# Two token units instead of four in the norm stage, half of the Wq casts on GpSimd, and the next tile's tokens quantized inside the feed-forward loop

### What does this kernel compute?

```python
xn   = layernorm(x)                                   # x: (4, 4096, 1024)
# attention: kv_latent = xn @ Wkv_down.T (rank 64); 8 heads of 256 in chunks of 2048 positions
attn = softmax((xn @ Wq.T) @ (kv_latent @ Wk_up.T).T / 16) @ (kv_latent @ Wv_up.T) @ Wo.T
# feed forward: every operand is rounded to FP4 in blocks of 16 (scale = blockmax / 6)
h    = silu(fq(xn) @ fq(w_gate).T) * (fq(xn) @ fq(w_up).T)
ffn  = fq(h) @ fq(w_down).T
out  = x + attn + ffn
```

### What does the change do?

Two of the four token units leave the norm stage. Iteration i of the feed forward (1 to 14) now quantizes tile i+1 instead of i+3, and the transposed read of the tile's tokens is issued right after the put of `h(i, 0)` instead of after that of `h(i-1, 2)`. Casts 4 to 7 of Wq go from ACT to POOL. The loads, the jobs and the order of the norms on DVE are rearranged. The last half tile is stored by SP instead of POOL. ACT's list of jobs has lost C4 to C7, since it follows `JOBS`.

```diff
-ORD = [0, 2, 4, 6, 1, 3, 5, 7, 8, 9, 10, 11, 12, 13, 14, 15]
+ORD = [0, 2, 1, 3, 4, 5, 6, 7, 8, 9, 10, 11, 12, 13, 14, 15]
...
-LOADS = [("x", 0), ("x", 1), ("w", 0), ("w", 1), ("x", 2), ("x", 3), ("w", 2), ("w", 3), ("w", 4), ("w", 5),
-         ("x", 4), ("x", 5), ("w", 6), ("w", 7)] + [("x", p) for p in range(6, 16)]
+LOADS = [("x", 0), ("x", 1), ("w", 0), ("w", 1), ("x", 2), ("x", 3), ("w", 2), ("w", 3), ("x", 4), ("x", 5),
+         ("w", 4), ("w", 5), ("x", 6), ("x", 7), ("w", 6), ("w", 7)] + [("x", p) for p in range(8, 16)]
...
-JOBS = """T0 T1 K0 C0 C1 W0 T2 Q00 T3 K1 Q01 C2 C3 W1 C4 C5 Q10 Q11 W2 Q20 Q21 T4 T5 K2 C6 Q02 C7 Q12 Q22 W3
-          T6 Q30 T7 Q31 T8 K3 Q03 T9 Q32 Q13 T10 K4 Q23 T11 Q33 T12 K5 T13 T14 K6 K7 T15 K8""".split()
+JOBS = """T0 T1 K0 C0 C1 W0 Q00 T2 T3 K1 Q01 C2 C3 W1 Q10 Q11 T4 T5 K2 W2 Q02 Q20 Q12 Q21 T6 Q22 T7 W3 K3 Q03
+          T8 Q30 Q13 T9 Q31 Q23 T10 K4 Q32 T11 Q33 T12 K5 T13 T14 K6 K7 T15 K8""".split()
...
-UNITS = [("x", t, 0, D) for t in ORD[:4]]
+UNITS = [("x", t, 0, D) for t in ORD[:2]]
...
 for _i in range(16):
-    if _i >= 1 and _i + 3 < 16:
-        UNITS.append(("x", ORD[_i + 3], 0, D))
+    if _i >= 1 and _i + 1 < 16:
+        UNITS.append(("x", ORD[_i + 1], 0, D))
     UNITS += [("h", _i, c0, cl) for c0, cl in HGR]
... SP, feed forward
                 put(k)
-                if kind == "h" and c0 == HGR[2][0] and i + 2 < 16:
-                    e.wait_ge(s_gu, 6 * (i + 1))
-                    load_xqT(i + 2)
+                if kind == "h" and c0 == 0 and 1 <= i < 15:
+                    e.wait_ge(s_gu, 6 * i)
+                    load_xqT(i + 1)
+            e.wait_ge(s_out, 17)
+            e.dma_start(out=o_out[...last half tile...], in_=xo[1][:, 512:1024]).then_inc(d_sl, 16)
+            e.wait_ge(d_sl, 16)
... POOL, norm stage
+            def cast(h):
+                m = LOAD_OF[("w", h)]
+                e.wait_ge(d_x[m % 7], 16 * (m // 7 + 1))
+                e.wait_ge(s_main, mains_before(f"W{h // 2 - 1}") + 2)
+                e.tensor_scalar(out=Wq_b[:, 2 * (h % 2):2 * (h % 2) + 2, :], in0=xr[m % 7][:, :, :], scalar1=1.0,
+                                scalar2=1.0, op0=ALU.mult, op1=ALU.mult).then_inc(s_cast, 1)
...
             for p in range(15):
...
+                if p in (5, 7):
+                    cast(p - 1)
+                    cast(p)
... DVE, norm stage
             token_unit(1)
             query_norms(0)
-            token_unit(2)
+            pair(4)
+            pair(5)
             key_norms(1)
-            pair(4)
+            pair(6)
             query_norms(1)
-            pair(5)
+            pair(7)
+            key_norms(2)
+            pair(8)
             query_norms(2)
-            token_unit(3)
-            pair(6)
-            key_norms(2)
-            pair(7)
+            pair(9)
             query_norms(3)
...
```

More of the change, by code:

```diff
@@ L45 @@
 KLAST = [0, 1, 2, 3, 4, 5, 6, 8]
-QGROUPS = [["Q00"], ["Q01", "Q10"], ["Q11", "Q20"], ["Q21", "Q02", "Q12"], ["Q22", "Q30"], ["Q31", "Q03"],
-           ["Q32", "Q13", "Q23"], ["Q33"]]
+QGROUPS = [["Q00"], ["Q01", "Q10"], ["Q11", "Q02", "Q20"], ["Q12", "Q21"], ["Q22", "Q03", "Q30"],
+           ["Q13", "Q31", "Q23"], ["Q32"], ["Q33"]]
 QGROUP_OF = {q: g for g, qs in enumerate(QGROUPS) for q in qs}
-UNITS = [("x", t, 0, D) for t in ORD[:4]]
+UNITS = [("x", t, 0, D) for t in ORD[:2]]
 KA = len(UNITS)
@@ L220, in build_program @@
     d_x = sems("d_x", 7)
-    d_xl = sem("d_xl")
+    d_xl, d_sl = sem("d_xl"), sem("d_sl")
     d_latn = sems("d_latn", 8)
@@ L288, in load @@
             def load(k):
-                e.wait_ge(s_q, k - 2)
+                if k > 2:
+                    e.wait_ge(s_q, k - 2)
                 e.dma_start(out=win[k % 3][:, 0:UNITS[k][3]], in_=unit_rows(k)).then_inc(d_win[k % 3], 16)
@@ L323, in _ @@
                 load_part(m)
-                if m == 0:
+                if m == 1:
                     e.dma_start(out=win[1][:, :], in_=WkvT2).then_inc(d_wkv, 16)
                     e.dma_start(out=win[2][:, :], in_=Wku).then_inc(d_wku, 16)
-                if m == 10:
+                if m == 13:
                     put(0)
-                if m == 11:
+                if m == 15:
                     put(1)
                     lat_transpose(0)
-                if m == 15:
-                    put(2)
+                if m == 18:
                     lat_transpose(1)
-                if m == 17:
-                    put(3)
-                if m == 20:
+                if m == 21:
                     lat_transpose(2)
+            e.wait_ge(s_wcast, 2)
             for k in range(KA, KA + 3):
@@ L362, in _ @@
                 put(k)
-                if kind == "h" and c0 == HGR[2][0] and i + 2 < 16:
-                    e.wait_ge(s_gu, 6 * (i + 1))
-                    load_xqT(i + 2)
+                if kind == "h" and c0 == 0 and 1 <= i < 15:
+                    e.wait_ge(s_gu, 6 * i)
+                    load_xqT(i + 1)
+            e.wait_ge(s_out, 17)
+            e.dma_start(out=o_out[ORD[15] * 128:(ORD[15] + 1) * 128, 512:1024], in_=xo[1][:, 512:1024]).then_inc(d_sl, 16)
+            e.wait_ge(d_sl, 16)
         @blk.gpsimd
@@ L419, in _ @@
                 if p < KA:
[L420 to L423, removed]
+                    if p == 1:
+                        e.wait_ge(s_wcast, 1)
                     normal(p, xr[LOAD_OF[("x", p)] % 7][:, 0, :])
+                if p in (5, 7):
+                    cast(p - 1)
+                    cast(p)
             for t in (30, 31):
@@ L514, in _ @@
             store(14)
[L515 to L518, removed]
+            e.wait_ge(s_out, 16)
+            e.dma_start(out=o_out[ORD[15] * 128:(ORD[15] + 1) * 128, 0:512], in_=xo[1][:, 0:512]).then_inc(d_st[1], 16)
             e.wait_ge(d_st[0], 128)
-            e.wait_ge(d_st[1], 144)
+            e.wait_ge(d_st[1], 128)
         @blk.tensor
@@ L941, in _ @@
             query_norms(0)
-            token_unit(2)
+            pair(4)
+            pair(5)
             key_norms(1)
-            pair(4)
+            pair(6)
             query_norms(1)
-            pair(5)
+            pair(7)
+            key_norms(2)
+            pair(8)
             query_norms(2)
-            token_unit(3)
-            pair(6)
-            key_norms(2)
-            pair(7)
+            pair(9)
             query_norms(3)
-            pair(8)
-            pair(9)
-            query_norms(4)
             pair(10)
@@ L958, in _ @@
             pair(11)
+            query_norms(4)
+            pair(12)
             query_norms(5)
-            pair(12)
+            pair(13)
             key_norms(4)
-            pair(13)
+            pair(14)
             query_norms(6)
-            pair(14)
-            query_norms(7)
-            key_norms(5)
             v.wait_ge(*pair_landed(15))
@@ L973, in _ @@
             statistics(16, 15, (1,))
+            key_norms(5)
+            query_norms(7)
             key_norms(6)
```

### What did one profiled run look like?

The page is one execution under the profiler, slowest core; times in us unless marked ns, Lnnn a source line. Parts: engine busy times, 40 slices in busy tenths (PEclk is TensorE's granted clock), DMA queues, the critical chain, the costliest instruction groups (busy, mean ns, idle before and its releaser), DMA issues.

```text
span 1161.9 us, 19300 instructions; the slowest of 8 cores (1157.1 to 1161.9 us)
## 1 busy us (share of the span) xinstructions
PE 1061.0 (91%) x6083; PEld 416.3 (36%) x6083; DVE 957.3 (82%) x1150; ACT 710.1 (61%) x774; POOL 396.2 (34%) x372
## 2 busy tenths in 40 slices
PE   2589799999999999999999979999999999999996
PEld 1344222222222222222222334444444444444442
DVE  5877659999999999988989877888988888887663
ACT  2668699999999999999999622222122222222220
POOL 4337513333333233333333233333333333322222
PEclk9789799999999999999999989999999999999999
DMA  9877494444554555555545442333344344433223
GB/s 282 277 227 225 63 180 119 119 105 97 119 115 103 116 116 119 122 88 106 102 112 112 65 98 60 90 91 95 81 98 92 98 98 98 93 74 72 55 61 98
DMA packets 162435, 131.83 MB, mean 113 GB/s; under 512 B 140704, under 2 KB 140832, under 8 KB 158880
## 3 DMA queue, kind: packets, MB, share of 16 engines
q1 hardware_dynamic: 153408, 104.97, 38.9%
q0 software_dynamic: 8928, 25.63, 9.0%
HBM read 88.76 MB, written 12.71 MB: 87 GB/s over the span
## 4 chain that ended last, share of the span: by engine, by line
PE 65%; DVE 15%; issue 10%; DMA 4%; POOL 4%; ACT 2%; DVEq 0%; SPq 0%; POOLq 0%; ACTq 0%
PE ps L669 13%; PE ps L672 13%; PE ps L642 12%; PE ps L691 11%; PE ps L611 9%; DVE win L865 4%; DVE Mb L868 3%; PE ps L560 3%; DVE bm L840 3%; PE ps L684 2%; DVE win L854 1%; POOL Mb L465 1%; DMA xr<-x_tok 1%; DMA sums_scr<-sraw 1%; DVE rcp L847 1%
## 5 line engine op out<-in xcount | busy, mean ns | idle before, releaser
L804 ACT ACTIVATE P<-ps,negB 128x1024 bf16<-128x1024 f32 x512 | 515.3, 1305 | 5.1 <-DVE negB L990 3.9
L642 PE MATMUL ps<-P,latN 128*64 128x512 bf16 x2048 | 320.2, 393 | 0.9 <-DVE qT L1007 0.5
L611 PE MATMUL ps<-qT,latT 64*128 64x512 bf16 x1024 | 201.9, 382 | 33.4 <-ACT P L804 4.1
L465 POOL TENSOR_TENSOR Mb<-win 128x1024 bf16<-128x1024 f32 (+1 forms) x68 | 125.3, 1843 | 188.6 <-DVE win L854 188.2
L769 ACT ACTIVATE Mb<-win 128x1024 bf16<-128x1024 f32 (+1 forms) x60 | 59.9, 999 | 191.7 <-DVE win L854 191.7
L669 PE MATMUL ps<-WgT,xqT 128*128 128x512 bf16 (+1 forms) x768 | 169.5, 364 | 7.6 <-DVE win L1047 7.4
L868 DVE SCALAR_TENSOR_TENSOR Mb<-Mb,win 128x1024 bf16<-128x1024 bf16 (+1 forms) x132 | 162.6, 1232 | 14.1 <-DVE win L865 0.5
L865 DVE SCALAR_TENSOR_TENSOR win<-Mb,win 128x1024 f32<-128x1024 bf16 (+1 forms) x132 | 157.1, 1190 | 17.6 <-POOL Mb L465 11.6
L672 PE MATMUL ps<-WuT,xqT 128*128 128x512 bf16 (+1 forms) x768 | 169.0, 363 | 0.0
L840 DVE TENSOR_REDUCE bm<-win 128x64 f32<-128x1024 f32 (+1 forms) x132 | 153.9, 1166 | 13.9 <-DMA win<-Wg 4.9
L815 ACT ACTIVATE gs<-ps 128x512 f32<-128x512 f32 x96 | 53.6, 559 | 178.3 <-PE ps L672 165.4
(11 more groups left out here) (84 smaller groups left out, 635.9 us busy)
## 6 DMA issues: line engine op xcount, KB each, us to landing
xr<-x_tok SPq DMA_DIRECT2D x15, 1024.0 KB, 10.2
win<-Wg SPq DMA_DIRECT2D x22, 512.0 KB, 3.8
win<-Wu SPq DMA_DIRECT2D x22, 512.0 KB, 3.7
xr<-Wq SPq DMA_DIRECT2D x8, 1024.0 KB, 13.6
win<-Wd SPq DMA_DIRECT2D x16, 512.0 KB, 4.1
xo<-x_tok POOLq DMA_DIRECT2D x16, 512.0 KB, 5.0
o_out<-xo POOLq DMA_DIRECT2D x15, 512.0 KB, 3.4
win<-x_tok SPq DMA_DIRECT2D x12, 512.0 KB, 4.6
```

What stands on the lines that cost most here:

```text
L465: e.tensor_tensor(out=Mb[k % 2][:, 0:cl], in0=win[k % 3][:, 0:cl], in1=win[k % 3][:, 0:cl], op=ALU.mult).then_inc(s_mp, 1)
L611: mm = e.matmul(ps[:, 2 * (ev % 2) + a, :], latT2[r, c * 128:(c + 1) * 128], qT[r, j, qc * 512:(qc + 1) * 512], start=True, stop=True)
L642: mm = e.matmul(ps[64 * a:64 * a + 64, b + n, :], latN[:, w0:w0 + 64], P[(32 * it + c) % 4][:, a * 512:(a + 1) * 512], start=(c == 0), sto ...
L804: e.activation(out=P[g % 4][:, :].rearrange("p (c n) -> p c n", c=2), in_=src, func=AF.Exp, bias=negB[:, j:j + 1], scale=SCALE).then_inc(s ...
```

### What were the times without the change?

| what | before |
|---|---|
| time, median of 3 runs | 1163.26 us (1162.2 to 1261.46) |
| profiled execution: its time / its span | 1163.46 us / 1161.9 us |
| busy, share of the span | PE 91%, DVE 82%, ACT 61%, POOL 34% |
| first exponential starts | 133.36 us |
| 0 to 50 us: busy PE, DVE, ACT, POOL | 19.58, 34.43, 21.05, 24.78 us |
| 50 to 100 us: the same | 40.81, 38.84, 36.29, 23.10 us |
| DMA share, 0 to 50 and 50 to 100 us | 0.88, 0.81 |
| 300 to 600 us: busy PE, DVE, ACT, POOL | 280.68, 270.92, 299.41, 103.39 us |
| 830 to 900 us: the same | 70.00, 60.49, 16.17, 27.35 us |

### What was predicted before the run?

No single engine was taken to fill the norm stage, whose chain passes through PE, ACT, DVE and POOL; PE fills the feed forward. 1163.3 - 12 + 7 = 1158, with the store at most a microsecond: 1157 us, range 1146 to 1168.

### Did it help?

The kernel now needs 0.86% more time.

| what | before | after |
|---|---|---|
| time, median | 1162.73 us (1161.43 to 1163.26, and one run of 1261.46) | 1173.07 us (1170.55 to 1173.96, 4 runs) |
| ratio to before, 95% interval | | 1.0086 (1.0070 to 1.0102) |
| profiled execution: span of the slowest core | 1161.92 us (core 0) | 1171.99 us (core 7) |
| first exponential starts | 133.36 us | 128.02 us |
| first to last gate matmul | 656.25 to 1127.30: 471.06 us | 650.87 to 1134.43: 483.56 us |

The change made the kernel slower by 0.86%.

A forecast was written before the change was run, and what follows sets the result against it.

The forecast's parts named there:

- the norm stage: Up to the first exponential: removing two token units gains 12 us in all, with loads and PE's jobs limiting more.
- the late read of the tokens: Feed forward: read behind the put of h(i, 0) brings tokens 0.2 to 0.9 us late in 14 iterations, costing 7 us.
- the moved last store: End of the program: storing the last half tile from SP gains a microsecond at most.
- the token unit that stood on the chain: Norm stage: DVE works on this unit from 69.93 to 78.82; its removal was counted in full, 8.9 us.
- 3 us for the other: Norm stage: the second departing unit costs DVE as much but stands beside PE work, so a third was counted.
- PE's own jobs: Norm stage: with the loads, they were said to leave little more to win than 12 us in all.
- The two more token units: Feed forward: DVE has room for them while PE is busy without a gap; only the later read can cost.
- The casts on GpSimd: Norm stage: the casts that move to POOL were said to have been mostly hidden; no size of their own.
- The way that was named to the other side: Whole kernel: norm stage gains only 4 us, tokens come 0.9 us late in each of 14 iterations, 1172 us in all.

### Why was the prediction wrong?

The prediction was 1157 us, a small gain; the kernel took 1173.07 us where it had taken 1162.73. The sum was -12 us for the norm stage, +7 us for the late read of the tokens in the feed forward and a microsecond at most of gain for the moved last store. All three terms were off, and all on the same side. Of the 16 us between forecast and measurement the norm stage makes about 6.5, the last store 5 to 7 and the late read 2.5 to 4.5.

**The main cause of the loss is the late read of the tokens, worth about 10 us.** SP now issues the transposed read of the next tile's tokens behind the put of h(i, 0), about 5.8 us before the gate matmuls that need it (894.16 to 899.99 us on core 7, where they waited). With the read moved up behind the put of the tokens, the feed forward, which had taken 476.8 to 483.6 us on the eight cores, took 469.1 to 471.0 us as before the change, and the kernel went from 1.0086 to 1.0004 times the time before. With the last store also undone, the same edit took it from 1.0051 to 0.9952. That is 0.8 to 1.0%, 9.5 to 11.5 us. The prediction had this mechanism, by 0.2 to 0.9 us in each of 14 iterations and 7 us in all; the size was off. On core 7 the steps from one gate matmul to the next, 30.24 us before, were 30.7 to 32.2 us in the iterations with such a read, that is 0.5 to 2.0 us late. The term was built with 4.0 us from issue to landing and some tenths for semaphores, as the read took in its old place. In its new place it took 4.3 us in the median on core 7 and 5.5 us in two of its iterations (issued at 861.98 and 894.16), and SP was busy issuing it for 2.1 us instead of 1.2. From the start of the put to the gate matmul (892.79 to 899.99 us) it was 7.2 us where 5.2 to 5.7 had been counted. Over the cores the median to landing was 3.3 to 4.0 us before the change, 3.9 to 4.3 after it and 3.2 to 4.1 with the read moved up. Just before the read, in the new place, SP issues the put of h(i, 0) and GpSimd the 512 KB store of an output tile; that these slow it was not tried.

**The step that failed outright is the last store, priced at a microsecond of gain.** No working was given for it, and the drain that ends the program behind the store was put at nothing. The last store does start earlier, 0.9 us after PE's end instead of 3.6. But GpSimd's drain at the end of the program went from 3.086 to 10.517 us on all eight cores. Moving this store alone, in the kernel before, made it slower by 0.45% (1168.10 against 1163.38 us); undoing it alone took the changed kernel from 1173.07 to 1169.11 us, and with the read moved up from 1162.86 to 1157.84 us. So the term was +4 to +6 us. That SP stores a half is not what makes the drain long: with GpSimd's half as two quarters the drain was 3.086 us with SP still storing the other half, and with no last store on GpSimd it was 10.517 us again, hidden for the most part because it started 5.6 us before SP's last store. What sets its length stays open. It was short whenever GpSimd issued two DMAs one behind the other at its end, but in just these runs it also issued 134 DMAs in all and not 133 or 132, and no run separates the two. The profile before had a 3.1 us drain in sight, and nothing in it says that the length can change. VectorE: DVE Perf Modes in the Trainium skill (section "The DRAIN you can't avoid") speaks of drains in the code that the runtime puts around a kernel and that take about 12 ns on all five engines. The drains here are recorded at a line of the kernel itself, so they need not be the same; at the end of the program they took from 7 ns on SP to 3.1 or 10.5 us on GpSimd.

**The gain of the norm stage was over-sized: 12 us expected, 5.3 us measured in the profiles, 0.48% or 5.6 us in time with the late read and the store both undone.** The whole 8.9 us of the token unit that stood on the chain were counted, and 3 us for the other. The unit did leave the chain, and DVE's busy time between 50 and 100 us fell from 38.84 to 23.60 us. But PE took the chain over: from 72 us to the first exponential its projections are 55% of the chain, where they were 25%, and PE was busy for 41.78 of those 50 us, against 40.81 before. A link taken out of a chain is worth no more than the distance to the next engine's own chain, and PE's was about 5 us away. This is read from the chain of waits and the busy times; no run isolates it, and none separates the two token units from the moved casts and the new order of loads and jobs. PE's own jobs were named as a limit, but no number was drawn from PE's busy time.

**What held.** The two more token units cost the feed forward nothing: with the read moved up its steps are 30.24 us with all fourteen. The attention stage kept its 522.9 us on the slowest cores. The casts on GpSimd made no wait on the path that the traces show. The range, 1146 to 1168 us, rested on two terms that could go wrong independently; it left the end of the program out altogether. The way that was named to the other side gave 1172 us, near the measured 1173, but by other terms: 4 us from the norm stage, 12.6 us of late tokens and no longer drain. That nearness is luck, and the range stopped short of it.

### What carries over to other kernels?

Where a DMA is moved in a queue that is served in order, its new deadline is a sum of its own: the issue before it, its own issue, its landing among the neighbours of the new place, and the wait that its consumer still has. When that sum comes near the slack, put the DMA where its source is ready instead: here moving it up by one put was worth about 10 us. Read the last records of the program as well as the stages: an engine that finishes last should have little left to close. Here it paid to give both last stores to SP, whose end took 7 ns, and to let GpSimd finish early (1154.68 and 1155.26 us, against 1162.86 us with one half on each).

### What did the runs show of the hardware?

- GpSimd's drain at the end of the program took one of two lengths, exact on all eight cores: 3.086 us in the four programs in which it issued two DMAs after PE's end, 134 in all, and 10.517 us in the four in which it issued one or none, 133 or 132 in all. Which of the two matters was not tried. The same instruction took 7 to 374 ns on SP, 0.7 us on DVE and 0.85 us on ACT.
- With two DMAs in a row at the end of GpSimd's program the second was held for 2.1 to 2.9 us with nothing in the profile to wait for, the same on all eight cores of a run; four in a row at 132.70 us went without a hold, in 2.14 us.
- For the last plain store SP was the faster issuer: 0.34 us of issue against 0.56 us, and no hold. DMA: Bandwidth & Descriptors in the Trainium skill (section "SWDGE vs HWDGE vs iDMA") gives plain transfers to SP or ACT. The trace agrees on the issue; but with one half on each engine the kernel took 1162.86 us, and it was faster with both halves on SP (1154.68 and 1155.26 us), with both on GpSimd (1157.84 us) and with GpSimd's half as two quarters (1156.86 us).
- The same 256 KB transposed read landed 3.4 us after its issue in the median where it stood behind the put of the tokens (slowest core; 3.2 to 4.1 us by core), and 4.3 us in the median, 5.5 us in two iterations of core 7, where it stood behind the put of h(i, 0) (slowest core; 3.9 to 4.3 us by core).
